# Attention stage of a conv-attention kernel: row maxima from three bf16 products with two heads per array pass, and denominators spread by DMA

## Chip, cores and metric

The kernel runs on one core of one Trainium2 chip. The metric is the device time of one execution in microseconds (us); the time shown is the median of three timed runs. TensorE is called PE here, VectorE DVE, ScalarE ACT, GpSimd POOL and SyncE SP.

## What is computed

The input `x` is 2 x 96 x 256 x 256 (float32). It is group-normalized; then comes a block of window attention and a convolutional MLP, another group normalization, and a clustering block. The part that matters here is the window attention: overlapping windows of 16 x 16 pixels at a step of 14, 19 x 19 = 361 of them per image, 256 tokens each, 4 heads with 16 channels for q and k and 24 for v.

```python
y = _layernorm(tok, norm1_w, norm1_b)
q = (y @ wq).reshape(b * n, ps * ps, HEADS, hd_q).transpose(0, 2, 1, 3)
k = (y @ wk).reshape(b * n, ps * ps, HEADS, hd_q).transpose(0, 2, 1, 3)
v = (y @ wv).reshape(b * n, ps * ps, HEADS, hd_v).transpose(0, 2, 1, 3)
scores = jnp.einsum('bhnd,bhmd->bhnm', q, k) / jnp.sqrt(jnp.float32(hd_q))
attn = jax.nn.softmax(scores, axis=-1)
out = jnp.einsum('bhnm,bhmd->bhnd', attn, v)
...
tok = out @ wproj + tok
...
y = _gelu(y @ fc1_w + fc1_b)
dw = jax.lax.conv_general_dilated(ymap, dw_w, window_strides=(1, 1), padding=((2, 2), (2, 2)), ...)
```

The windows' results are added at their places and halved where two overlap. After that come a layer norm, the first linear layer to 192 channels with GELU (stage expand), a 5 x 5 depthwise convolution with GELU that is added (stage conv), and the second linear layer (stage contract).

## The kernel before

The program is a chain of stages: stats, norm1, attend, expand, conv, contract, affine, cluster. Each has a block in which the five engines run their own instruction streams and wait on semaphores; `after(eng, s, per, t, k)` waits until semaphore `s` has reached `t * per + k`. `pipeline` calls a `step(t, m, has)` for each step, some of them ahead of the first and behind the last window, and `m` is the buffer of window `t`. The order inside a step is written by hand, engine by engine, and an engine works strictly in that order.

In `stage_attend` a step handles one window position of both images at once (T2 = 512 columns), so there are NP = 361 windows. Different parts of a step belong to different windows:

- PE multiplies the staged pixels of window t+2 by `wqk` (L535). ACT casts the result to bf16 (`parts` 0, L601), DVE subtracts that from it (`rest`, L683), ACT casts the rest (`parts` 1, L608), and POOL subtracts again (`parts` 2, L747). So q and k lie in three bf16 parts, 64 rows each.
- SP waits for the last part (L464) and stacks the parts with twelve DMAs of 64 rows (L468 to L471): six rows of 16 partitions in `qs` and six in `ks`, chosen so that one product over 96 partitions adds the six leading products of parts.
- `s_unit` (L483) makes the scores of window t, query rows on partitions: eight units of two matmuls (L487) into one bank of `psS` each, two banks in turn. `reduce` (L660) takes the maxima of each unit on DVE (L665).
- The negative maxima, in two bf16 parts, are transposed by PE (L524) and copied to `nmt` (L674). ACT issues one DMA that puts them as two more rows, 96 and 97, into `qs` (L595); `ks` has ones there.
- `t_unit` (L492) makes the transposed scores of window t-1 less their maxima (L497, over 98 partitions), after a wait for that DMA. ACT takes the exponentials (L588).
- `pv` (L502) multiplies them by v (L509), which carries a column of ones per head, so row 24 of each head's 32 in `psO` is the denominator. ACT copies `psO` to `os_` (L605).
- A matmul with the constant `denom` (L549) spreads the denominators over each head's 32 rows. ACT takes the exponential of the negative logarithm (L614, L616), DVE multiplies (L693), PE projects with `wp` (L573), ACT copies to `pw` (L623) and POOL adds that to the strip `av` (L765, L766).

In `stage_expand` SP stores the 192 channels to `hidden` in DRAM (L945). In `stage_conv` SP loads a channel (L1115) with four small DMAs for its taps (L1117) and stores the channel's result (L1123).

Of the kernel before, what the change touches and what calls it, by code (L numbers as in the profile page):

```python
# [18 lines left out]
F32 = mybir.dt.float32  # L19
# [38 lines left out]
def constants():  # L58
# [11 lines left out]
    denom = np.zeros((P, P), np.float32)  # L70
    for h in range(HEADS):
        denom[h * VW + DV, h * VW:(h + 1) * VW] = 1.0
    onecols = np.zeros((1, P), np.float32)
    onecols[0, DV::VW] = 1.0
# [5 lines left out]
    return dict(c_pairs=pairs, c_fold=fold, c_batch=batch, c_same=same, c_headc=headc, c_first=first, c_ident=ident, c_groups=groups, c_centre=centre, c_mean=mean, c_denom=denom, c_onecols=onecols)  # L80
# [123 lines left out]
def stage_affine(nc, e, gain, shift, tag):  # L204

    NT = HW // T
    with ExitStack() as ctx:
# [6 lines left out]
        std = sb("std", [C, B])  # L214
        pm = ctx.enter_context(nc.psum_tensor(f"{tag}_pm", [C, 2, T], F32))
        done = ctx.enter_context(nc.semaphore(f"{tag}_done"))
        rooted = ctx.enter_context(nc.semaphore(f"{tag}_rooted"))
        summed = ctx.enter_context(nc.semaphore(f"{tag}_summed"))
        block = ctx.enter_context(nc.Block())

# [18 lines left out]
        @block.tensor  # L239
        def _(pe):  # L240
            pe.wait_ge(done, 2)
            nc.tensor.matmul(pm[:, 0, 0:B], e.groups[:], mv[:, :, 0], start=True, stop=True).then_inc(summed, 1)
            pe.wait_ge(done, 6)
            nc.tensor.matmul(pm[:, 1, 0:B], e.groups[:], spread[:], start=True, stop=True).then_inc(summed, 1)
# [132 lines left out]
def stage_attend(nc, e):  # L377
# [15 lines left out]
    KQ = 6 * DQ  # L393
    KM = KQ + 2
    U = 4
    SC = PS * W
    with ExitStack() as ctx:
# [4 lines left out]
        def sem(name):  # L402
# [8 lines left out]
        w_in = sb("w_in", [C, 2 * QK + C])  # L411
        n1w, n1b = sb("n1w", [C, 1]), sb("n1b", [C, 1])
        denom = sb("denom", [P, P])
# [12 lines left out]
        rcp = sb("rcp", [P, T2])  # L426
        pw = sb("pw", [C, T2])
        psS = ctx.enter_context(nc.psum_tensor("at_psS", [P, 2, T], F32))
# [4 lines left out]
        w_loaded, w_done, w_bias, ready = sem("w_loaded"), sem("w_done"), sem("w_bias"), sem("ready")  # L433
        y_in, staged, a_out = sem("y_in"), sem("staged"), sem("a_out")
# [5 lines left out]
        t_mm, t_exp, pv_mm, o_sb, d_mm, d_ln, d_rcp, o_n, p_mm, p_sb, acc, fin = (  # L440
            sem(n) for n in ("t_mm", "t_exp", "pv_mm", "o_sb", "d_mm", "d_ln", "d_rcp", "o_n", "p_mm", "p_sb", "acc", "fin"))
# [7 lines left out]
        def _(sp):  # L449
            wsrc = ((w_in[:, 0:QK], a["L0_conv_wq"]), (w_in[:, QK:2 * QK], a["L0_conv_wk"]),  # L450
                    (w_in[:, 2 * QK:], a["L0_conv_wv"]), (denom[:], a["c_denom"]),
# [26 lines left out]
        def _(pe):  # L478
# [23 lines left out]
            def pv(t, m, b):  # L502
                after(pe, t_exp, 4, t, 2 * b + 2)
                if b == 0:
                    after(pe, v_sb, 1, t, 1)
                    after(pe, d_ln, 1, t)
# [1336 lines left out]
```

## Time and profile before

| | us |
|---|---|
| median of three timed runs | 9726.7 |
| lowest and highest | 9717.39 and 9735.26 |
| the profiled execution | 9715.73 |
| its span, first to last instruction | 9714.1 |
| stage attend in it | 660 to 4516 |
| stage expand | 4516 to 5665 |
| stage conv | 5665 to 6530 |

The span is what the profile shows, and the profiled execution's time holds a little more around it. Busy shares of engines are unions of their instructions. Issuing a DMA is not counted as busy: SP and the queues of ACT and POOL appear as SPq, ACTq and POOLq. Matmuls overlap, and a group's mean length is longer than the distance from one to the next; their pace is read from starts in the timeline.

### The profile page before, as it was taken

To read this page: it belongs to the slowest core of one execution; us is meant where nothing else is said; L and a number is where in the kernel's file an instruction comes from. 1 tells how busy PE (TensorE), PEld (TensorE's weight loads), DVE (VectorE), ACT (ScalarE), POOL (GpSimd) and SP (SyncE) were. 2 spreads that over 40 slices of the span, in tenths; PEclk is the share of its full clock that TensorE was granted. 3 is DMA by queue.
4 is the path that set the end of the run, shared out by engine and by line. 5 is a ranking of instruction groups with operands and counts; after the bars stand their busy time and mean duration, and the time that the engine had idled before them with its cause. 6 is when DMAs were issued, how large, how long until landed. Compare 5 with 4: busy or idle time off the path is not lost. (4 is left out here: it accounts for less than half of the span.)

```text
span 9714.1 us, 166508 instructions
## 1 busy us (share of the span) xinstructions
PE 8491.1 (87%) x47619; PEld 4250.7 (44%) x47619; DVE 6046.7 (62%) x11587; ACT 5531.9 (57%) x8674; POOL 1820.9 (19%) x2460
## 2 busy tenths in 40 slices
PE   2979999999999999996888879986766999989998
PEld 1325555555555555552322335542222555545554
DVE  6347777777777777774344446653334777757776
ACT  2976777777777777775888842221112444434444
POOL 0002333333333333332000012223332000000000
PEclk9989999999999999998999999997777999989999
DMA  7653333333333333323888889999997011111110
GB/s 270 201 173 94 115 108 101 103 113 110 102 101 113 114 101 102 109 96 99 197 197 192 197 228 306 307 290 274 285 273 208 26 52 52 39 39 52 52 52 26
DMA packets 1072225, 1376.88 MB, mean 142 GB/s; under 512 B 120994, under 2 KB 892258, under 8 KB 1053346
## 3 DMA queue, kind: packets, MB, share of 16 engines
q1 hardware_dynamic: 1029216, 1263.12, 45.2%
q0 software_dynamic: 30672, 110.12, 4.2%
q10 hardware_dynamic: 12274, 2.96, 0.1%
q8 instruction: 21, 0.34, 0.0%
q14 instruction: 42, 0.34, 0.0%
HBM read 655.98 MB, written 432.93 MB: 112 GB/s over the span
## 5 line engine op out<-in xcount | busy, mean ns | idle before, releaser
L665 DVE TENSOR_REDUCE at_mx<-at_psS 128x2 f32<-128x512 f32 x2888 | 1895.7, 688 | 378.7 <-PE at_psS L487 309.1
L588 ACT ACTIVATE at_pr<-at_psT 128x1024 f32<-128x1024 f32 x1444 | 1439.1, 1022 | 516.6 <-PE at_psT L497 516.6
L487 PE MATMUL at_psS<-at_ks,at_qs 96*128 96x256 bf16 x5776 | 997.9, 274 | 5.4 <-DMA at_ks<-at_parts 3.0
L497 PE MATMUL at_psT<-at_qs,at_ks 98*128 98x256 bf16 x5776 | 873.9, 273 | 97.4 <-DMA at_qs<-at_nmt 97.4
L1263 PE MATMUL ct_ps<-ct_zin,ct_w 96*96 96x512 f32 x1024 | 627.1, 781 | 291.2 <-DVE ct_out L1302 252.4
L1146 PE MATMUL cv_ps<-cv_hin,cv_band 128*128 128x390 f32 x2304 | 779.6, 496 | 87.5 <-POOL cv_band L1134 79.6
L487 PEld LDWEIGHTS at_psS<-at_ks,at_qs 96*128 96x128 bf16 x5776 | 506.5, 98 | 626.9 <-DVE at_mx L665 359.3
L509 PE MATMUL at_psO<-at_pr,at_vs 128*32 128x256 f32 x11552 | 773.0, 385 | 2.1 <-ACT at_pr L588 2.1
L1177 DVE TENSOR_TENSOR cv_z<-cv_d,cv_hin 64x1152 f32<-64x1152 f32 x384 | 539.4, 1405 | 315.5 <-ACT cv_d L1162 309.5
L497 PEld LDWEIGHTS at_psT<-at_qs,at_ks 98*128 98x128 bf16 x5776 | 522.4, 97 | 339.4 <-issue 281.5
L1146 PEld LDWEIGHTS cv_ps<-cv_hin,cv_band 128*128 128x128 f32 x2304 | 427.8, 190 | 439.6 <-POOL cv_band L1134 71.2
L747 POOL TENSOR_TENSOR at_parts<-at_rest,at_parts 128x512 f32 (+1 forms) x361 | 416.5, 1154 | 1082.7 <-ACT at_parts L608 1082.5
L1573 ACT ACTIVATE cl_fsq<-cl_ps_p 128x512 f32<-128x512 f32 x512 | 305.8, 597 | 543.2 <-PE cl_ps_p L1450 543.1
L1450 PE MATMUL cl_ps_p<-cl_g,cl_wft 97*128 97x512 f32 x1024 | 553.7, 624 | 44.8 <-ACT cl_g L1567 44.7
L1162 ACT ACTIVATE cv_d<-cv_ps,cv_bias 128x1170 f32<-128x1170 f32 x192 | 237.4, 1237 | 605.8 <-PE cv_ps L1146 493.6
L1276 ACT ACTIVATE ct_res<-ct_xin,ct_shift,ct_gain 96x1024 f32<-96x1024 f32 x128 | 151.7, 1232 | 755.4 <-DMA ct_ain<-attended 755.4
L1450 PE MATMUL cl_ps_p<-cl_g,cl_wvt 97*128 97x512 f32 x1024 | 577.2, 647 | 0.3
L972 PE MATMUL ex_ph<-ex_yt,ex_w1n 96*96 96x512 f32 x1024 | 516.7, 630 | 59.4 <-ACT ex_hid L1007 59.3
L1134 POOL COPY cv_band<-cv_bandr 128x256 f32<-128x256 f32 x192 | 219.3, 1142 | 1800.5 <-DMA cv_bandr<-taps_padded 1796.0
L1302 DVE TENSOR_TENSOR ct_out<-ct_ps,ct_res 96x512 f32<-96x512 f32 x256 | 159.5, 680 | 583.8 <-DMA x<-ct_out 534.2
L1263 PEld LDWEIGHTS ct_ps<-ct_zin,ct_w 96*96 96x96 f32 x1024 | 214.5, 217 | 703.6 <-issue 430.9
L509 PEld LDWEIGHTS at_psO<-at_pr,at_vs 128*32 128x32 f32 x11552 | 301.3, 109 | 485.1 <-ACT at_pr L588 282.7
(205 smaller groups left out, 14842.4 us busy)
## 6 DMA issues: line engine op xcount, KB each, us to landing
at_qs<-at_parts SPq DMA_DIRECT2D x2166, 64.0 KB, 2.5
at_ks<-at_parts SPq DMA_DIRECT2D x2166, 64.0 KB, 2.5
hidden<-ex_hid SPq DMA_DIRECT2D x144, 792.0 KB, 9.6
cv_hin<-hidden SPq DMA_DIRECT2D x192, 594.0 KB, 4.8
hidden_sum<-cv_z SPq DMA_DIRECT2D x192, 576.0 KB, 4.4
ct_zin<-hidden_sum SPq DMA_DIRECT2D x126, 768.0 KB, 15.7
at_ys<-y_normed POOLq DMA_DIRECT2D x152, 384.0 KB, 5.0
stats_xin<-x SPq DMA_DIRECT2D x24, 2048.0 KB, 7.1
```

The source lines that it names most:

```text
L487: mm = nc.tensor.matmul(psS[:, u % 2, (h % 2) * TOK:(h % 2 + 1) * TOK], qs[0:KQ, m, h, b * TOK + nt * P:b * TOK + nt * P + P], ks[0:KQ, m, ...
L497: mm = nc.tensor.matmul(psT[:, u % 2, h % 2, kt * TOK:(kt + 1) * TOK], ks[0:KM, m, h, b * TOK + kt * P:b * TOK + kt * P + P], qs[0:KM, m, ...
L509: mm = nc.tensor.matmul(psO[h * VW:(h + 1) * VW, b * TOK:(b + 1) * TOK], vs[:, m, b * 2 + kt, h * VW:(h + 1) * VW], pr[:, 2 * b + h // 2, ...
L588: nc.scalar.activation(pr[:, u].rearrange("p h k n -> p h (k n)"), psT[:, u % 2, :, :], ACT.Exp).then_inc(t_exp, 1)
L665: nc.vector.tensor_reduce(mx[:, 2 * hp:2 * hp + 2, b * 2 + nt], psS[:, u % 2, :].rearrange("p (h k) -> p h k", h=2), AX.X, ALU.max).then_i ...
L747: nc.gpsimd.tensor_tensor(part[:, 2, :], rest[:], part[:, 1, :], ALU.subtract).then_inc(qk_lo, 1)
L972: nc.tensor.matmul(ph[:, k % 2, :], w1n[:, k % 2 * C:(k % 2 + 1) * C], yt[:, o, s * T:(s + 1) * T], start=True, stop=True).then_inc(h_mm, 1)
L1146: mm = nc.tensor.matmul(ps[:, m % 2, j, 0:JN * NO].rearrange("p (k b o) -> p (k b) o", k=JN, b=B), band[:, m, sh].rearrange("p s r -> p (s ...
L1177: nc.vector.tensor_tensor(z[rows, m].rearrange("p k b w -> p (k b) w"), d[rows, m % 2].rearrange("p j (q o) -> p (j q) o", o=WB + 1)[:, :, ...
L1263: mm = nc.tensor.matmul(ps[:, s, :], w2[:, k, :], zin[:, m, k, :, s, :], start=(k == 0), stop=(k == G - 1))
L1450: nc.tensor.matmul(ps_p[:, u % 2, :], w[:, f * P:(f + 1) * P], g[:, m, h * T:(h + 1) * T], start=True, stop=True).then_inc(S["p_mm"], 1)
L1573: nc.scalar.activation(fsq[:, m, f, h * T:(h + 1) * T], ps_p[:, u % 2, :], ACT.Square).then_inc(S["f_sq"], 1)
```

## The change

- Of the six products of parts, the scores for the maxima keep three (high by high, high by middle, middle by high). They lie in 48 partitions, and two pairs of heads lie at partitions 0 and 64, so that a matmul uses 48 partitions and two heads can share a pass of the array. The other three products of a pair lie in the other pair's half, at partitions 64 and 0, and the transposed scores still use all six (with the maxima, 114 partitions, of which 16 are zero).
- For that SP issues 24 DMAs of 32 rows per window in place of twelve of 64, and the weights' channel order changes.
- A unit of scores is now four matmuls into both banks of `psS`, and one maximum over both; there are four units per window in place of eight, and each waits for the maximum before it.
- The matmul with `denom` is gone. Four DMAs on SP spread the denominator rows of `os_` to the tile `rb`; ACT's logarithm and exponential work on `rb`, one window later than before, and so do the multiplication, the projection and the adding (LAG 6 in place of 5).
- The DMA of the maxima moves from ACT to SP. The cast of the rest moves from ACT to POOL.
- `hidden` is laid out by slab, so expand stores longer runs, and conv loads nine runs per partition in place of one. Conv's store moves from SP to ACT. The group matrix is loaded in the affine stage in place of the start; `w_in` shares memory with `pw`.

```diff
-    KQ = 6 * DQ
+    HALF = P // 2
+    KS3 = 3 * DQ
+    KQ = HALF + KS3
     KM = KQ + 2
+    LEAD, REST = ((0, 0), (0, 1), (1, 0)), ((1, 1), (0, 2), (2, 0))
@@ SP @@
             def step(t, m, has):
-                n = (m + 2) % U
+                n, l = (m + 2) % U, (m - 1) % U
+                if has(t - 1):
+                    after(sp, nmt_sb, 1, t - 1, 1)
+                    sp.dma_start(qs[KQ:KM, l, :, :], nmt[:, :]).then_inc(maxrow[l], 16)
+                if has(t - 2):
+                    after(sp, o_sb, 1, t - 2, 1)
+                    for h in range(HEADS):
+                        sp.dma_start(rb[h * VW:(h + 1) * VW, :],
+                                     os_[h * VW + DV:h * VW + DV + 1, :].unsqueeze(1).to_broadcast([1, VW, T2])).then_inc(spread, 16)
                 if has(t + 2):
                     after(sp, qk_lo, 1, t + 2, 1)
                     sp.nop().then_inc(e.passed, 1)
                     after(sp, t_mm, 4, t - 1)
-                    for row, part in enumerate((0, 0, 0, 1, 1, 2)):
-                        sp.dma_start(qs[row * DQ:(row + 1) * DQ, n],
-                                     parts[0:QK, n % 2, part, :]).then_inc(stacked[n], 16)
-                    for row, part in enumerate((0, 1, 2, 0, 1, 0)):
-                        sp.dma_start(ks[row * DQ:(row + 1) * DQ, n],
-                                     parts[QK:2 * QK, n % 2, part, :]).then_inc(stacked[n], 16)
-            pipeline(sp, NP, U, 2, 0, step)
+                    for pair in range(2):
+                        two, mine = slice(2 * pair, 2 * pair + 2), slice(pair * QK // 2, (pair + 1) * QK // 2)
+                        its = slice(QK + pair * QK // 2, QK + (pair + 1) * QK // 2)
+                        for row, (pq, pk) in enumerate(LEAD):
+                            at = slice(HALF * pair + row * DQ, HALF * pair + (row + 1) * DQ)
+                            sp.dma_start(qs[at, n, two, :], parts[mine, n % 2, pq, :]).then_inc(stacked[n], 16)
+                            sp.dma_start(ks[at, n, two, :], parts[its, n % 2, pk, :]).then_inc(stacked[n], 16)
+                        for row, (pq, pk) in enumerate(REST):
+                            at = slice(HALF * (1 - pair) + row * DQ, HALF * (1 - pair) + (row + 1) * DQ)
+                            sp.dma_start(qs[at, n, two, :], parts[mine, n % 2, pq, :]).then_inc(stacked[n], 16)
+                            sp.dma_start(ks[at, n, two, :], parts[its, n % 2, pk, :]).then_inc(stacked[n], 16)
+            pipeline(sp, NP, U, 2, 2, step)
@@ PE @@
             def s_unit(t, m, u):
-                b, nt, hp = u // 4, u // 2 % 2, u % 2
-                after(pe, s_max, 8, t, u - 1)
-                for h in (2 * hp, 2 * hp + 1):
-                    mm = nc.tensor.matmul(psS[:, u % 2, (h % 2) * TOK:(h % 2 + 1) * TOK],
-                                          qs[0:KQ, m, h, b * TOK + nt * P:b * TOK + nt * P + P],
-                                          ks[0:KQ, m, h, b * TOK:(b + 1) * TOK], start=True, stop=True)
+                b, hh = u // 2, u % 2
+                after(pe, s_max, 4, t, u)
+                for nt in range(2):
+                    for pair in range(2):
+                        rows, h = slice(HALF * pair, HALF * pair + KS3), 2 * pair + hh
+                        mm = nc.tensor.matmul(psS[:, pair, nt * TOK:(nt + 1) * TOK],
+                                              qs[rows, m, h, b * TOK + nt * P:b * TOK + nt * P + P],
+                                              ks[rows, m, h, b * TOK:(b + 1) * TOK], start=True, stop=True)
                 mm.then_inc(s_mm, 1)
...
-                if has(t - 2):
-                    after(pe, o_sb, 1, t - 2, 1)
-                    nc.tensor.matmul(psO[:], denom[:], os_[:], start=True, stop=True).then_inc(d_mm, 1)
...
+                    pe.wait_ge(maxrow[l], stack_count(t - 1, l, U) * 16)
+                    t_unit(t - 1, l, 0)
+                if has(t):
+                    s_unit(t, m, 2)
@@ ACT @@
-                    nc.scalar.dma_start(qs[KQ:KM, l, :, :], nmt[:, :]).then_inc(maxrow[l], 16)
+                if has(t - 3):
+                    after(act, spread, HEADS * 16, t - 3, HEADS * 16)
+                    nc.scalar.activation(rb[:], rb[:], ACT.Ln).then_inc(d_ln, 1)
+                    after(act, d_ln, 1, t - 3, 1)
+                    nc.scalar.activation(rb[:], rb[:], ACT.Exp, scale=-1.0).then_inc(d_rcp, 1)
...
-                    nc.scalar.copy(parts[:, n % 2, 1, :], rest[:]).then_inc(qk_mid, 1)
@@ DVE @@
-                nc.vector.tensor_reduce(mx[:, 2 * hp:2 * hp + 2, b * 2 + nt], psS[:, u % 2, :].rearrange("p (h k) -> p h k", h=2),
-                                        AX.X, ALU.max).then_inc(s_max, 1)
+                nc.vector.tensor_reduce(mx[:].rearrange("p (a k) g -> p a k g", a=2)[:, :, hh, 2 * b:2 * b + 2],
+                                        psS[:].rearrange("p a (n k) -> p a n k", n=2), AX.X, ALU.max).then_inc(s_max, 1)
@@ POOL @@
+                nc.gpsimd.tensor_copy(part[:, 1, :], rest[:]).then_inc(qk_mid, 1)
                 after(pool, qk_mid, 1, p, 1)
                 nc.gpsimd.tensor_tensor(part[:, 2, :], rest[:], part[:, 1, :], ALU.subtract).then_inc(qk_lo, 1)
@@ expand, conv, build @@
-                            sp.dma_start(hid6[g, :, :, r:r + RW, k, :],
-                                         hid[:, o, g].rearrange("c s r b w -> c s r (b w)")).then_inc(stored[o], 16)
+                            sp.dma_start(hid6[g, :, k, :, r * B * PW:(r + RW) * B * PW],
+                                         hid[:, o, g].rearrange("c s r b w -> c s (r b w)")).then_inc(stored[o], 16)
...
-                    sp.dma_start(hin[:, m].rearrange("p k b w -> p (k b w)"), hid3[bass.ds(c, 1)].squeeze(0)).then_inc(loaded[m], 16)
+                    sp.dma_start(hin[:, m].rearrange("p k b w -> p k (b w)"), hid3[bass.ds(c, 1)].squeeze(0)).then_inc(loaded[m], 16)
...
-                    sp.dma_start(z3[bass.ds(t - 1, 1)].squeeze(0), z[:, o].rearrange("p k b w -> p k (b w)")).then_inc(stored[o], 16)
...
+                    nc.scalar.dma_start(z3[bass.ds(t - 1, 1)].squeeze(0), z[:, o].rearrange("p k b w -> p k (b w)")).then_inc(stored[o], 16)
...
-    e.hid = dram("hidden", (MLP, PH, RS, NS, B * PW))
+    e.hid = dram("hidden", (MLP, NS, PH, RS, B * PW))
```

## Rows read from the trace of the kernel before

**Rows 1.** The page's first part: busy us (share of the span) and instructions per engine.

```profile
PE 8491.1 (87%) x47619; PEld 4250.7 (44%) x47619; DVE 6046.7 (62%) x11587; ACT 5531.9 (57%) x8674; POOL 1820.9 (19%) x2460
```

**Rows 2.** Busy time by stretch: attend, expand, conv, contract; last three: clock, DMA share, GB/s.

```profile
660.00:4516.00 3856.00, 3584.29 (x28521) 1993.38 (x28521) 2772.05 (x5067) 2648.42 (x3611) 1312.56 (x2200) 0.98 0.33 103
4516.00:5665.00 1149.00, 968.08 (x2056) 332.50 (x2056) 461.28 (x516) 995.01 (x1408) 0.00 (x0) 0.95 0.80 189
5665.00:6530.00 865.00, 779.64 (x2304) 427.77 (x2304) 544.46 (x405) 238.73 (x193) 219.30 (x192) 0.98 0.99 297
6530.00:7446.00 916.00, 627.13 (x1024) 214.47 (x1024) 317.89 (x514) 151.72 (x128) 288.87 (x64) 0.74 1.02 275
```

**Rows 3.** The same view, middle of attention: PE, PEld, DVE, ACT, POOL, clock, DMA share.

```profile
1000.00:4000.00 3000.00, 2869.66 (x22917) 1596.38 (x22916) 2210.34 (x4063) 2127.38 (x2901) 1044.94 (x1774) 1.00 0.34 107
```

**Rows 4.** Waits of PE, 1000 to 4000: who for whom, us in total, times, longest.

```profile
PE at_psT L497 <- DMA at_qs<-at_nmt: 81.8, 112, 1.7
PE at_psM L573 <- DVE at_rcp L693: 48.4, 290, 0.4
```

**Rows 5.** Waits of SP's queue, same stretch and columns.

```profile
SPq L464 <- POOL at_parts L747: 638.6, 290, 4.0
SPq L468 <- PE at_psT L497: 13.6, 23, 0.6
```

**Rows 6.** Timeline of SP in one window: start, us, line, what, count.

```profile
2522.95 3.73 SPq L468 DMA_DIRECT2D at_qs<-at_parts  x6
2526.73 3.87 SPq L471 DMA_DIRECT2D at_ks<-at_parts  x6
```

**Rows 7.** The stack DMAs' lines, 1000 to 4000: ns min/median/max, and landing.

```profile
L468 SPq DMA_DIRECT2D at_qs<-at_parts x1740: 547/594/617, 1005.4 to 3997.4; - x194
DMA to landing us min/median/max: 2.4/2.5/2.6
...
L471 SPq DMA_DIRECT2D at_ks<-at_parts x1742: 593/594/1487, 999.7 to 4000.0; - x194
```

**Rows 8.** Timeline of SP at the start of attention.

```profile
662.59 0.43 SPq L455 DMA_DIRECT2D at_n1w<-L_conv_norm_w  x1
663.06 0.43 SPq L455 DMA_DIRECT2D at_n1b<-L_conv_norm_b  x1
663.53 1.61 SPq L458 DMA_DIRECT2D at_wp<-L_conv_wproj  x4
709.27 3.89 SPq L468 DMA_DIRECT2D at_qs<-at_parts  x6
```

**Rows 9.** The line of the maxima's DMA, 1000 to 4000: ns min/median/max.

```profile
L595 ACTq DMA_DIRECT2D at_qs<-at_nmt x291: 620/621/642, 1000.2 to 3998.9; - x146
```

**Rows 10.** Timeline of PE in one window, four groups in a row.

```profile
2509.80 0.61 PE L487 MATMUL at_psS<-at_ks,at_qs 96*128 96x256 bf16 x4
2510.25 0.60 PE L497 MATMUL at_psT<-at_qs,at_ks 98*128 98x256 bf16 x4
2510.69 1.02 PE L549 MATMUL at_psO<-at_os,at_denom 128*128 128x512 f32 x2
2511.55 0.38 PE L487 MATMUL at_psS<-at_ks,at_qs 96*128 96x256 bf16 x2
```

**Rows 11.** Groups by line, 1000 to 4000: busy us, mean ns, idle before and releaser.

```profile
L665 DVE TENSOR_REDUCE at_mx<-at_psS 128x2 f32<-128x512 f32 x2322 | 1524.2, 688 | 304.2 <-PE at_psS L487 247.7
L487 PE MATMUL at_psS<-at_ks,at_qs 96*128 96x256 bf16 x4645 | 799.8, 274 | 0.0
L747 POOL TENSOR_TENSOR at_parts<-at_rest,at_parts 128x512 f32 x290 | 334.5, 1154 | 823.4 <-ACT at_parts L608 823.2
```

**Rows 12.** SP's wait ahead of each window's stack DMAs, whole trace: first and last start.

```profile
L464 SPq EVENT_SEMAPHORE  x361: 17/17/17, 709.2 to 4421.9; - x181
```

**Rows 13.** Waits of ACT in expand: us in total, times, longest.

```profile
ACT ex_sq L1014 <- PE ex_pc L978: 113.6, 199, 67.7
ACT ex_hid L1007 <- PE ex_ph L972: 68.7, 331, 1.0
```

**Rows 14.** Conv's tap loads on SP: ns min/median/max.

```profile
L1117 SPq DMA_DIRECT2D cv_bandr<-taps_padded x768: 316/326/1182, 5679.2 to 6511.7; - x192
```

More of the change, by code:

```diff
@@ L79, in constants @@
     first = np.broadcast_to(np.arange(NC1, 0, -1, dtype=np.float32), (P, 64, NC1)).copy()
-    return dict(c_pairs=pairs, c_fold=fold, c_batch=batch, c_same=same, c_headc=headc, c_first=first, c_ident=ident, c_groups=groups, c_centre=centre, c_mean=mean, c_denom=denom, c_onecols=onecols)
+    return dict(c_pairs=pairs, c_fold=fold, c_batch=batch, c_same=same, c_headc=headc, c_first=first, c_ident=ident, c_groups=groups, c_centre=centre, c_mean=mean)
 class Env:
@@ L240, in _ @@
         def _(pe):
+            pe.wait_ge(known, 16)
             pe.wait_ge(done, 2)
[L242 removed]
+            nc.tensor.matmul(pm[:, 0, 0:B], groups[:], mv[:, :, 0], start=True, stop=True).then_inc(summed, 1)
             pe.wait_ge(done, 6)
[L244 removed]
+            nc.tensor.matmul(pm[:, 1, 0:B], groups[:], spread[:], start=True, stop=True).then_inc(summed, 1)
         @block.scalar
@@ L572, in step @@
                         after(pe, nmt_sb, 1, min(t, NP))
+                        if has(t - 4):
+                            after(pe, p_sb, 1, t - 4, 1)
                     nc.tensor.matmul(psM[0:C, :], wp[:], rcp[:], start=True, stop=True).then_inc(p_mm, 1)
@@ L575, in step @@
                     pv(t - 1, l, 0)
-                if has(t - 1):
                     t_unit(t - 1, l, 3)
-            pipeline(pe, NP, U, 2, 2, step)
+            pipeline(pe, NP, U, 2, 3, step)
         @block.scalar
@@ L683, in step @@
                     nc.vector.tensor_tensor(rest[:], psM[:], parts[:, n % 2, 0, :], ALU.subtract).then_inc(qk_rest, 1)
+                if has(t - 3):
+                    after(dve, d_rcp, 1, t - 3, 1)
+                    after(dve, p_mm, 1, t - 3)
+                    nc.vector.tensor_tensor(rcp[:], os_[:], rb[:], ALU.mult).then_inc(o_n, 1)
                 if has(t):
-                    for u in range(3, 6):
-                        reduce(t, u)
+                    reduce(t, 1)
                 if has(t + 2):
@@ L1119, in step @@
                                              [[PH, RS], [TQ * PH, 2], [1, RS * PH]])).then_inc(loaded[m], 16)
-                if has(t - 1):
-                    o = (m - 1) % U
-                    after(sp, added, 2, t)
-                    sp.dma_start(z3[bass.ds(t - 1, 1)].squeeze(0), z[:, o].rearrange("p k b w -> p k (b w)")).then_inc(stored[o], 16)
-            pipeline(sp, MLP, U, U, 1, step)
-            for m in range(U):
-                sp.wait_ge(stored[m], 16 * (MLP // U))
+            pipeline(sp, MLP, U, U, 0, step)
         @block.gpsimd
```

133 lines of the change are left out of this document (58 added, 75 removed).

## The prediction

> **What bounds the kernel now.** I read the page's first part first, the busy time by engine: PE is busy 87% of the span [rows 1], so by this view alone PE is the engine to relieve. The table of stages says where that matters: attention takes 3856 us (660 to 4516), expand 1149, conv 865, and PE's granted clock is 0.98 in attention [rows 2]. In the middle of that stage PE is busy 2870 of 3000 us [rows 3]. 290 windows run there (the projection, once per window, waits 290 times [rows 4]): one window costs 10.34 us, and PE works 9.9 us of it. VectorE (2210 us) and ScalarE (2127 us) have a quarter to spare. PE's own waits are short: 82 us for the maxima's DMA and 48 us for the normalized values [rows 4], 0.45 us per window together.
>
> The engine that no busy share shows is SP, since issuing is not counted as busy. Its waits are 638.6 + 13.6 us in these windows [rows 5], 2.25 us each. So SP is occupied 8.09 us of 10.34, and all it does there is issue twelve DMAs. The rows of one window show them back to back: six for qs, whose first starts at 2522.95, then six for ks from 2526.73 [rows 6]: 3.78 us for six starts, 0.63 us from one to the next. The median length is 594 ns in both groups [rows 7]. Twelve starts are 7.56 us; the remaining 0.53 us per window is the handling of waits and the few issues that take up to 1.49 us. SP is 78% occupied.
>
> **The change, part by part.**
>
> **SP, the part that decides.** Twelve DMAs of 64 rows become 24 of 32 rows (two head pairs, six rows of parts, q and k). Four more spread the denominators from one row to 32, and the maxima's DMA moves here from ScalarE's queue: 29 per window in place of 12. The trace has no issue of exactly the new shape, so I bound it. From above: today's stack DMAs, 0.63 us, or 8.09 / 12 = 0.674 us with all overheads scaled; they are the same kind of move (SBUF to SBUF, rows of 1 KB regrouped on the way). From below: plain loads that follow one another start 0.47 us apart (662.59, 663.06, 663.53 [rows 8]), and the four short loads of wp take 1.61 us, 0.40 us each [rows 8]. What size does is told by the maxima's DMA: 32 rows, 8 KB, regrouped too, and 621 ns [rows 9]. Half the rows and an eighth of the bytes do not make it cheaper, so I take 0.63 us for the 24 (15.12 us) and 0.62 + 0.04 = 0.66 us for the maxima. The spread keeps 32 rows on both sides and lies between the plain and the regrouped kind, 0.47 to 0.63; I take 0.55, four are 2.20 us. With the 0.53 us of before: 18.5 us per window, against 10.34 now. Ends: 28 x 0.47 + 0.66 + 0.53 = 14.35 us, and 28 x 0.674 + 0.66 + 0.53 = 20.06 us.
>
> How much of it hides? Today the issuing hides behind PE; nothing is long enough to hide 18.5 us. The maxima's DMA is now queued behind the 24 of the step before, and PE cannot start the transposed scores of a window without it. So PE waits once per step for SP, does its tail and the next step's head, and stands at the same wait again. SP itself should hardly wait. What it needs in a step (nmt, os, the split parts) hangs on PE work that the previous maxima released: 2.5 us of landing [rows 7], at most PE's 8.15 us (below), then the copy, the subtraction and two GpSimd passes, some 0.6 + 0.7 + 2 x 1.15 us (the last by GpSimd's subtraction [rows 11]): 14.3 us, less than 18.5.
>
> The rows show SP's issuing at 78% of a window while the DMA engines are 34% busy [rows 3, 5]. The Trainium skill's page DMA: Bandwidth & Descriptors, section "Issuing engines are not separate DMA queues", speaks against my step: the sequencer time that starting a DMA takes is, it says, usually small relative to the DMA itself. By it 29 issues would cost nothing and the time would be the third rival's; by the rows they cost 18.5 us.
>
> **PE, VectorE, ScalarE, GpSimd.** The denominators' matmul goes: it starts at 2510.69 and its successor at 2511.55 [rows 10], 0.86 us. The sixteen score matmuls start 0.11 us apart (four from 2509.80 to 2510.25 [rows 10]); two at a time they save 0.88 us. So PE's 9.9 us become 8.15. VectorE has four maxima of 1024 columns for eight of 512 at 688 ns [rows 11]: 0 to -0.7 us. ScalarE loses the cast and the issue of the maxima; GpSimd gains the cast, bounded by its 1154 ns subtraction on the same tile [rows 11], and is only 35% busy [rows 3]. A unit of scores now takes both banks, so PE waits for each maximum; other PE work stands between. All this is worth 1.74 us per window while PE binds, and nothing once SP does; it is covered by the 8 us by which SP is longer.
>
> **Attention's sum.** The first stack DMA goes out at 709.27 [rows 8], 48.5 us after the stage's first load. The last window's issues start at 4421.9 [rows 12] and take 8 us, so 86 us follow them to the end at 4516; one more step of lag adds some 9. 361 x 18.5 + 48.5 + 95 = 6822 us against 3856: +2966 us.
>
> **Expand and conv.** Storing hidden by slab makes runs of 2112 B of runs of 528 B; loading it then makes nine runs of 528 B of one of 4752 B. Expand is bound by ScalarE, 995 of 1149 us busy [rows 2], which waits for PE, not for transfers [rows 13]. I take -20 us, ends -60 and 0. Conv keeps the DMA engines full, 0.99, at 297 GB/s, 300 if wholly full; expand's mix with its 528 B runs gets 189 at 0.80, 236 if full [rows 2]. A channel's load of 608 kB at 236 in place of 300 costs 0.55 us, times 192 is +105 us. On the other side PE is busy 780 of conv's 865 us [rows 2]: some 40 us to gain, if the store's move to ScalarE's queue lets transfers overlap better. I take +40. The group matrix's load moves beside the aggregation of the affine stage: 0.
>
> **Sum.** 2966 - 20 + 40 = +2986 us. The profiled execution took 9715.7 us (span 9714.1), 11 us under the median of three, 9726.7. So 12702 us for a run like the profiled one, and 12710 against the median.
>
> **The rivals.**
>
> First, fewer rows make an issue cheaper and 0.47 us is right: 14.35 us per window, 361 x 14.35 + 143.5 = 5324, +1468, 11215 us with the other stages. For it: the plain loads. Against: the 32-row DMA at 621 ns.
>
> Second, 0.40 us as for wp: 12.4 us per window, 10510 us; towards 0.33 us it meets today's time, and this is where "same" lies.
>
> Third, the other side: SP does not bind. It decides from 28c + 1.19 < 10.34, an issue under 0.33 us. Then PE's 8.15 us with today's 0.45 us of waits are the window: 361 x 8.6 + 143.5 = 3248, -608 + 20, 9140 us. For it: the tap loads of conv, 326 ns each by their own length [rows 14]. Against: every regrouped move. The Trainium skill's page TensorEngine Tiling (Array Packing), section "Key Properties", says that a change of tiling mode drains the array. By the rows a drain is at most a matmul's length less its spacing, 0.274 [rows 11] - 0.11 us; eight changes per window are 1.3 us, which would leave 9.9 us per window and about 9600 us.
>
> Fourth, slower still: PE, idle for some 8 us at a time, is granted the 1.2 GHz level. Contract shows the like: PE 627 of 916 us busy, granted clock 0.74 [rows 2]. PE's 8.15 us would be 16.3, and with 2.5 us of landing and some 1.7 us of waits for a maximum and an exponential PE's loop is 20.5 us, longer than SP's 18.5: 13440 us.
>
> **How the numbers follow.** Forecast 0.72, first rival 0.12, second 0.04, third 0.06, fourth 0.06. The range takes in the forecast with its ends (14.35 and 20.06 us: 11215 and 13275) and so the first rival: 11150 to 13280. Faster by over 0.2% (about what a measurement can tell from no change) 0.06, same 0.02, slower 0.92.
>
> **What would show it.** In SP's rows: 24 stack DMAs of about 0.6 us without gaps, hardly a wait for GpSimd. PE waiting for the maxima's DMA some 8 us per window, near 3000 us in all; PE's busy share in attention about half and its clock lower. Attention ending near 7480 us, conv at some 4.6 us per channel. I am wrong if a 32-row issue takes under 0.5 us, if SP's rows show gaps, or if attention ends before 6000 us.

## The result, and the profile after

The changed kernel takes 14106.8 us (median of four runs, 14100.8 to 14114.4) against 9731.0 us for the kernel before beside it: a ratio of 1.4497, 95% interval 1.4472 to 1.4522. The forecast of 12710 us had the direction and the cause, but the time lies 827 us above the range's upper end.

The table of stages of the changed kernel (attend, expand, conv, contract; columns as in [rows 2]):

```profile
659.60:8916.30 8256.70, 4361.97 (x27799) 1794.50 (x27799) 2660.33 (x3625) 2487.84 (x3250) 1611.32 (x2561) 0.67 0.40 60
8916.30:10039.00 1122.70, 941.58 (x2056) 323.10 (x2056) 461.57 (x516) 993.40 (x1408) 0.00 (x0) 0.98 0.69 194
10039.00:10894.00 855.00, 775.11 (x2304) 430.26 (x2304) 553.29 (x406) 238.74 (x193) 187.94 (x192) 0.98 1.07 301
10894.00:11845.00 951.00, 621.04 (x1024) 213.25 (x1024) 318.43 (x515) 152.23 (x129) 289.02 (x64) 0.73 1.02 265
```

Against [rows 2] attention grew by 4401 us, expand lost 26, conv lost 10 and contract gained 35. Their sum, +4400, is all of the difference of the two profiled executions (14114.4 - 9715.7 = 4398.7). In attention PE is busy 4362 of 8257 us and its granted clock has gone from 0.98 to 0.67, a mean between its two levels (1.2 GHz is 0.5, 2.4 GHz is 1.0).

What ends the windows stands in SP's timeline. One window, from the last stack DMA of the one before to the next maxima's DMA:

```profile
4019.87 0.60 SPq L490 DMA_DIRECT2D at_ks<-at_parts  x1
4020.99 0.66 SPq L470 DMA_DIRECT2D at_qs<-at_nmt  x1
4021.76 3.18 SPq L474 DMA_DIRECT2D at_rb<-at_os  x4
4025.27 2.01 SPq L485 DMA_DIRECT2D at_qs<-at_parts  x1
4027.32 1.87 SPq L486 DMA_DIRECT2D at_ks<-at_parts  x1
4029.33 0.57 SPq L485 DMA_DIRECT2D at_qs<-at_parts  x1
4029.95 0.59 SPq L486 DMA_DIRECT2D at_ks<-at_parts  x1
...
4041.99 0.59 SPq L489 DMA_DIRECT2D at_qs<-at_parts  x1
4042.63 0.59 SPq L490 DMA_DIRECT2D at_ks<-at_parts  x1
4043.33 0.66 SPq L470 DMA_DIRECT2D at_qs<-at_nmt  x1
```

From one L470 to the next it is 22.34 us: 0.77 for the maxima, 3.51 until the four spreads are out, 4.06 for the first two stack DMAs, 13.95 for the other 22 (0.634 each), and 0.05. Inside this window SP is never without an issue for longer than 0.33 us. (The 0.5 us ahead of 4020.99 is the jump at the end of the loop, once in four windows; with it the mean window is 22.5 us.) SP's waits from 660 to 8900 (who for whom, us in total, times, longest) say the same:

```profile
SPq L485 <- PE at_psT L517: 161.7, 357, 0.6
SPq L478 <- POOL at_parts L752: 53.9, 1, 53.9
SPq L474 <- ACT at_os L617: 14.9, 3, 8.8
SPq L470 <- DVE at_nmt L679: 10.7, 2, 6.4
```

The first row, 0.45 us per window, is hardly a wait. What SP asks for there is the transposed scores of the window before, and PE had done those when it came to stand at 4013.30 (4023.01 - 9.71 in PE's rows below). The row counts a later step of the same semaphore, which falls into SP's long issue at 4025.27. That leaves some 80 us in the whole stage. In [rows 5] SP waited 2.20 us of each window for GpSimd; here one such wait is left in the whole stage. The other side of it is the page's costliest group, the transposed scores (busy, mean ns, idle before and releaser):

```profile
L517 PE MATMUL at_psT<-at_qs,at_ks 114*128 114x256 bf16 x5776 | 1374.5, 387 | 3369.3 <-DMA at_qs<-at_nmt 3367.2
```

PE stands 3367 us, 9.3 us per window, for the maxima's DMA, where the same wait was 81.8 us in 290 windows before [rows 4]. PE's timeline shows one window's work, its first and last group, and the wait behind it:

```profile
4023.01 1.03 PE L517 MATMUL at_psT<-at_qs,at_ks 114*128 114x256 bf16 x4 [9.71 <-DMA at_qs<-at_nmt]
...
4035.50 1.13 PE L562 MATMUL at_psM<-at_wv,at_xw 97*128 97x128 f32 x8 [0.54 <-DVE at_rest L685]
4045.37 1.03 PE L517 MATMUL at_psT<-at_qs,at_ks 114*128 114x256 bf16 x4 [8.75 <-DMA at_qs<-at_nmt]
```

From 4023.01 to 4036.63 PE works, 13.6 us with small gaps; then it stands until the next maxima have landed.

### The profile page after: what moved, and what is told of

Same layout as the page of the kernel before. It is cut to its first block and busy times, and to the rows that moved or that the text cites. A ratio compares the mean times of both kernels' runs of the same rounds, so it can differ in the third digit from the quotient of the medians.

```text
span 14112.8 us, 167241 instructions
## 1 busy us (share of the span) xinstructions
PE 9232.1 (65%) x46897; PEld 4045.0 (29%) x46897; DVE 5943.6 (42%) x10145; ACT 5369.0 (38%) x8313; POOL 2088.5 (15%) x2821
## 5 line engine op out<-in xcount | busy, mean ns | idle before, releaser
L517 PE MATMUL at_psT<-at_qs,at_ks 114*128 114x256 bf16 x5776 | 1374.5, 387 | 3369.3 <-DMA at_qs<-at_nmt 3367.2
L670 DVE TENSOR_REDUCE at_mx<-at_psS 128x4 f32<-128x1024 f32 x1444 | 1765.4, 1223 | 3846.0 <-PE at_psS L507 3824.8
L517 PEld LDWEIGHTS at_psT<-at_qs,at_ks 114*128 114x128 bf16 x5776 | 593.8, 125 | 4104.7 <-issue 3919.9
L529 PE MATMUL at_psO<-at_pr,at_vs 128*32 128x256 f32 x11552 | 974.1, 466 | 3.3 <-ACT at_pr L598 3.3
L770 POOL TENSOR_TENSOR at_av<-at_av,at_pw 96x64 f32 (+1 forms) x342 | 134.8, 394 | 5033.0 <-ACT at_pw L625 5033.0
L507 PE MATMUL at_psS<-at_ks,at_qs 48*128 48x256 bf16 x5776 | 722.4, 340 | 146.1 <-DVE at_mx L670 131.6
L584 PE MATMUL at_psM<-at_rcp,at_wp 128*96 128x512 f32 x722 | 689.9, 1059 | 13.4 <-DVE at_rcp L689 13.4
L679 DVE COPY at_nmt<-at_psM 32x128 bf16<-32x128 bf16 x361 | 76.6, 212 | 1242.1 <-PE at_psM L543 1242.1
L562 PE MATMUL at_psM<-at_wv,at_xw 97*128 97x128 f32 x2888 | 411.4, 286 | 202.1 <-DVE at_rest L685 202.1
L750 POOL CAST at_parts<-at_rest 128x512 f32 (+1 forms) x361 | 293.8, 814 | 1104.8 <-DVE at_rest L685 1093.9
```

The source lines that it names most:

```text
L507: mm = nc.tensor.matmul(psS[:, pair, nt * TOK:(nt + 1) * TOK], qs[rows, m, h, b * TOK + nt * P:b * TOK + nt * P + P], ks[rows, m, h, b * T ...
L517: mm = nc.tensor.matmul(psT[:, u % 2, h % 2, kt * TOK:(kt + 1) * TOK], ks[0:KM, m, h, b * TOK + kt * P:b * TOK + kt * P + P], qs[0:KM, m, ...
L529: mm = nc.tensor.matmul(psO[h * VW:(h + 1) * VW, b * TOK:(b + 1) * TOK], vs[:, m, b * 2 + kt, h * VW:(h + 1) * VW], pr[:, 2 * b + h // 2, ...
L584: nc.tensor.matmul(psM[0:C, :], wp[:], rcp[:], start=True, stop=True).then_inc(p_mm, 1)
L670: nc.vector.tensor_reduce(mx[:].rearrange("p (a k) g -> p a k g", a=2)[:, :, hh, 2 * b:2 * b + 2], psS[:].rearrange("p a (n k) -> p a n k" ...
```

## The experiments

For each run the mean window is worked out from attention's length in its trace: (length - 143.5) / 361, the 143.5 us being the prediction's fixed part; the distance from window to window in the traces agrees within 0.1 us. A run told of without an interval is one execution. The changed kernel's is (8256.7 - 143.5) / 361 = 22.47 us.

Theory S: SP's issuing sets the window. Its rivals: PE's loop at a low clock sets it (P, in some of the expectations C), or the order of the queues, a wait behind a long queue (Q). A second question runs through it: what the spread costs, since the first two stack DMAs behind it took 2.01 and 1.87 us, not 0.59.

### The number of issues

**b_split24** is the kernel before with each stack DMA cut into two of 32 rows, and nothing else:

```diff
-  sp.dma_start(qs[row * DQ:(row + 1) * DQ, n],
-               parts[0:QK, n % 2, part, :]).then_inc(stacked[n], 16)
+  for x in range(2):
+      d, q = slice(row * DQ + x * DQ // 2, row * DQ + (x + 1) * DQ // 2), slice(x * QK // 2, (x + 1) * QK // 2)
+      sp.dma_start(qs[d, n], parts[q, n % 2, part, :]).then_inc(stacked[n], 16)
...
```

> The kernel before with each of its twelve stack DMAs cut in two of 32 rows, and nothing else. Theory S: SP needs 24 x 0.634 + 0.53 = 15.75 us per window against 10.34, and the time is about 11680 us. Rival B (bytes, not the number, set it): 9730 us.

Measured: 12375.6 us (before beside it: 9721.7), a window of 17.57 us. The timeline has the issues back to back:

```profile
4001.28 8.53 SPq L474 DMA_DIRECT2D at_ks<-at_parts  x12
4010.47 8.55 SPq L470 DMA_DIRECT2D at_qs<-at_parts  x12
4019.06 1.39 SPq L474 DMA_DIRECT2D at_ks<-at_parts  x2
```

From 4010.47 to 4019.06 it is 0.716 us from one to the next. Twelve more issues alone, with the same bytes and PE's work untouched, cost 2654 us. S holds in kind; its number was 700 us short, because a DMA that ends in 8 partitions cost 0.716 us and not 0.63. Half the rows made an issue dearer here, not cheaper.

**a_twelve** goes the other way: the changed kernel with 12 stack DMAs. The two images share an array pass in place of two pairs of heads, so one DMA of 64 source rows serves both halves:

```diff
-  for pair in range(2):
-      two, mine = slice(2 * pair, 2 * pair + 2), slice(pair * QK // 2, (pair + 1) * QK // 2)
...
+  for g in range(2):
+      for row in range(3):
+          at = slice(HALF * g + row * DQ, HALF * g + (row + 1) * DQ)
...
+              sp.dma_start(dst[at, n], images(rows, n % 2, *two)).then_inc(stacked[n], 16)
```

> The changed kernel with its 24 stack DMAs folded to 12: the two images, not two pairs of heads, share an array pass, so that each DMA carries 64 source rows and two images in turn; the spread of the denominators, the maxima's DMA on SP and the rest stay. Theory S (SP's issuing, 0.634 us for each stack DMA, plus 6.2 us for the spread, sets the window): 12 x 0.634 = 7.6 us less of 22.4, 14.8 us per window, 361 x 7.6 = 2747 us less of 14107, about 11360 us. Theory P (PE's loop at its low clock, 20.5 us in the prediction's fourth rival, stands right behind SP): at most 2 us per window come back, 13400 us or more.

Measured: 11539.9 us, 2567 us less, window 15.40. That is theory S, whose number was 2747: the missing 180 us are 0.5 us per window. About half of them are in SP's rows behind the spread, where now a third stack DMA takes longer than 0.59 us (0.90 us in the mean of the windows from 1500 to 4300):

```profile
4005.84 2.06 SPq L490 DMA_DIRECT2D at_qs<-at_parts  x1
4007.95 1.93 SPq L490 DMA_DIRECT2D at_ks<-at_parts  x1
4009.92 0.84 SPq L490 DMA_DIRECT2D at_qs<-at_parts  x1
```

Taking the 12 issues out gives back 2567 of the 4376 us by which the change is slower. (What the parts cost doesn't add up to 4376, since SP had 2.25 us of waits in each window before, which took in the first of the new work.) The rule that the prediction cited, that starting a DMA usually takes little beside the DMA itself (the Trainium skill, DMA: Bandwidth & Descriptors, section "Issuing engines are not separate DMA queues"), does not hold here: by it these two runs would have taken their parents' times, and they differ from them by (17.57 - 10.34) / 12 = 0.60 and (22.47 - 15.40) / 12 = 0.59 us of window for each issue.

### The spread of the denominators

**a_nospread** leaves the four DMAs out; ScalarE reads `os_` in their place.

```diff
...
-  after(act, spread, HEADS * 16, t - 3, HEADS * 16)
-  nc.scalar.activation(rb[:], rb[:], ACT.Ln).then_inc(d_ln, 1)
+  after(act, o_sb, 1, t - 3, 1)
+  nc.scalar.activation(rb[:], os_[:], ACT.Square).then_inc(d_ln, 1)
```

> The changed kernel without the four spread DMAs; ScalarE takes a square of os_ itself into rb, so the denominators are left out. Theory S: SP loses the stretch from the first spread to the first stack DMA (3.5 us) and the 2.65 us by which two stack issues are longer than 0.63 us: a window of 16.2 us, 11870 us in all. Rival C: the spread is in no loop of PE, so 13900 or more.

Measured: 11927.5 us, window 16.43. The prediction's sum without its 2.20 us for the spread is 16.31. So all of the miss is in the spread: 22.47 - 16.43 = 6.04 us per window, 2.7 times the 2.20 us.

**a_rows** keeps four DMAs of the same 64 KB and the same destinations, but each reads 32 different rows and not one row 32 times (and a square stands for the logarithm).

```diff
-  sp.dma_start(rb[h * VW:(h + 1) * VW, :],
-               os_[h * VW + DV:h * VW + DV + 1, :].unsqueeze(1).to_broadcast([1, VW, T2])).then_inc(spread, 16)
+  sp.dma_start(rb[h * VW:(h + 1) * VW, :], os_[h * VW:(h + 1) * VW, :]).then_inc(spread, 16)
...
```

> The changed kernel, but each of the four spread DMAs copies 32 different rows of os_ to rb in place of one row 32 times: same number, same bytes, same queue, same waits. The denominators are then wrong, and the logarithm is a square so that the values stay finite. Theory S (SP binds, and reading one partition 32 times holds its queue up): the spread costs four plain starts, some 2.6 us, and the two long stack issues behind it go; a window falls from 22.4 to about 18.9 us, the time from 14107 to about 12820 us. Rival B (the spread's bytes or its number cost it): no change, 14100. Rival C (PE's loop at the low clock binds): no change, 14100.

Measured: 12837.5 us, window 18.93. This is nearly the forecast's 18.5 us and its 12710. In its timeline the four issues and what stands between them and the next take 2.70 us, and the issues behind the spread are as short as all others:

```profile
4011.91 2.44 SPq L474 DMA_DIRECT2D at_rb<-at_os  x4
4014.61 0.58 SPq L484 DMA_DIRECT2D at_qs<-at_parts  x1
4015.24 0.58 SPq L485 DMA_DIRECT2D at_ks<-at_parts  x1
```

Landing shows the difference (DMA to landing, min/median/max). The first row is the spread of the changed kernel, the second that of a_rows:

```profile
DMA to landing us min/median/max: 4.6/5.8/7.4
```

```profile
DMA to landing us min/median/max: 1.9/2.0/2.0
```

Same bytes, same destinations: 5.8 us from one partition, 2.0 us from 32. Reading one row 32 times costs 22.47 - 18.93 = 3.54 us of SP's time per window, 1269 us in all.

**a_one_spread** brings the same reads in one DMA, with the four rows in its outermost dimension:

```diff
-  for h in range(HEADS):
-      sp.dma_start(rb[h * VW:(h + 1) * VW, :],
-                   os_[h * VW + DV:h * VW + DV + 1, :].unsqueeze(1).to_broadcast([1, VW, T2])).then_inc(spread, 16)
+  sp.dma_start(rb[:],
+               os_[DV::VW, :].unsqueeze(1).to_broadcast([HEADS, VW, T2])).then_inc(spread, 16)
...
```

> The changed kernel with the four spread DMAs put into one, which reads the four denominator rows 32 times each: the same 256 KB from the same four partitions, one issue in place of four. Theory I (the price is in the issues, 3.2 us for four, and only the 2.65 us by which the two stack DMAs behind them are late is the transfer's): three issues less, 1.9 to 2.5 us per window, 13200 to 13420 us. Theory D (the price is the transfer: while the four rows are being read so often the queue takes nothing more, however many issues bring it): less than 1 us per window, 13750 to 14110 us, with the issues behind the spread late by as much more as the spread's own issue is shorter.

Measured: 13449.7 us, window 20.56; 30 us outside theory I's numbers, and far below D's. Three issues fewer save 1.91 us per window, 0.64 each. But the hold-up stays, so it is the transfer's:

```profile
4000.17 0.62 SPq L473 DMA_DIRECT2D at_rb<-at_os  x1
4001.05 0.61 SPq L484 DMA_DIRECT2D at_qs<-at_parts  x1
4001.72 2.21 SPq L485 DMA_DIRECT2D at_ks<-at_parts  x1
4003.98 2.34 SPq L484 DMA_DIRECT2D at_qs<-at_parts  x1
4006.36 0.59 SPq L485 DMA_DIRECT2D at_ks<-at_parts  x1
```

Two stack DMAs are still held up, by 3.4 us together. In the changed kernel it is the same 3.4 us: 2.7 for its two stack DMAs, and 0.7 for the last of its four spread issues, which is held already:

```profile
4023.64 1.31 SPq L474 DMA_DIRECT2D at_rb<-at_os  x1
```

So four issues cost 0.63 us each, like all others, and the transfer costs 3.4 us beside them.

**a_spread_act** issues the four from ScalarE's queue, right behind the copy of `psO`.

```diff
-  after(sp, o_sb, 1, t - 2, 1)
-  for h in range(HEADS):
-      sp.dma_start(rb[h * VW:(h + 1) * VW, :],
...
   nc.scalar.copy(os_[:], psO[:]).then_inc(o_sb, 1)
+  after(act, o_sb, 1, t - 2, 1)
+  for h in range(HEADS):
+      nc.scalar.dma_start(rb[h * VW:(h + 1) * VW, :],
...
```

> The changed kernel with the four spread DMAs issued from ScalarE's queue, right behind the copy to os_, in place of SP's. Theory S, if only SP's own queue is held: as without the spread, some 16.2 us per window and 11900 us. Theory S2, if the 16 DMA engines that both queues share are held: stack DMAs stay slow behind the spread, 18 to 19 us per window, 12500 to 12900 us. Rival C: 14100.

Measured: 13392.2 us, window 20.50: both numbers missed. S falls; S2 has the kind right, and its size is 500 us short. ScalarE's row (start, us) and SP's, beside it:

```profile
4004.10 4.09 ACTq L615 DMA_DIRECT2D at_rb<-at_os  x4
```

```profile
4005.89 0.58 SPq L480 DMA_DIRECT2D at_qs<-at_parts  x1
4006.52 2.60 SPq L481 DMA_DIRECT2D at_ks<-at_parts  x1
4009.17 1.54 SPq L480 DMA_DIRECT2D at_qs<-at_parts  x1
4010.75 1.63 SPq L481 DMA_DIRECT2D at_ks<-at_parts  x1
4012.42 0.59 SPq L480 DMA_DIRECT2D at_qs<-at_parts  x1
```

SP no longer issues the spread, but three of its stack DMAs are held up by 4.0 us together while it is in transit. So the hold-up is not a matter of one queue's order: DMAs of another queue delay SP's issues as well.

### The order of the queues, and PE's clock

**a_maxrow_act** gives the maxima's DMA back to ScalarE's queue, so that it no longer stands behind the 24.

```diff
-  after(sp, nmt_sb, 1, t - 1, 1)
-  sp.dma_start(qs[KQ:KM, l, :, :], nmt[:, :]).then_inc(maxrow[l], 16)
...
+  after(act, nmt_sb, 1, t - 1, 1)
+  nc.scalar.dma_start(qs[KQ:KM, l, :, :], nmt[:, :]).then_inc(maxrow[l], 16)
```

> The changed kernel with the maxima's DMA back on ScalarE's queue. Theory S: only SP's issue of it goes, 0.76 us of 22.4 per window, so some 13830 us. Rival Q (the place of the maxima behind the 24 in SP's order is what costs, since PE waits for them): PE is released about 10 us earlier in each window and the time falls by 2000 us or more.

Measured: 14047.7 us, window 22.28. PE's long wait stands at the maxima's DMA, yet taking it out of SP's queue is worth 0.19 us per window: theory Q falls. The wait is where the lack of SP's time appears, not its cause. S's 13830 is 218 us lower, so most of the 0.72 us taken from SP came back. The trace shows where: SP is held up longer by the spread, 4.1 us per window in the mean against 3.6 in the changed kernel (what its issues of over 0.8 us take beyond 0.595 us). In 74 of 357 windows, which are longer than 23 us, it is held for about 5 us or more, as here, already among the four spread issues that took 3.18 us in the changed kernel:

```profile
3106.20 7.10 SPq L471 DMA_DIRECT2D at_rb<-at_os  x4
```

Why the other queue's DMA lengthens the hold-up is not shown.

**a_warm** and **a_warm2** fill PE's wait with matmuls that nobody reads, 72 over 48 partitions (rows 0 to KS3) and 28 over 112 (rows 0 to KQ, shown).

```diff
+  if has(t) and has(t - 2):
+      after(pe, t_exp, 4, t - 1, -1)
+      for k in range(WARM):
+          nc.tensor.matmul(psT[:, 0, 0, 0:TOK], ks[0:KQ, m, 0, 0:P], qs[0:KQ, m, 0, 0:TOK], start=True, stop=True)
   pe.wait_ge(maxrow[l], stack_count(t - 1, l, U) * 16)
```

> The changed kernel with 72 idle matmuls (48 x 128 by 48 x 256, bf16) on PE ahead of its wait for the maxima, so that PE does not stand still there and is granted 2.4 GHz for the work behind the wait; nothing else is changed and the results are overwritten. Theory S (SP binds): the granted clock rises well above 0.6 and the time stays within 1% of 14107 us. Rival C (PE's loop at the low clock binds): PE's work behind the wait gets up to twice as fast and the time falls by 1000 us or more.

> The changed kernel with 28 matmuls of 112 partitions and 256 columns that nobody reads, ahead of PE's wait for the maxima's DMA, where PE stands idle for some 9 us per window: about 3 to 6 us of work in the gap. Theory S (SP sets the window; PE's clock is of no matter): within 1% of 14107 us, 13960 to 14250, whatever the granted clock does. Theory P (the 1.2 GHz level decides): the clock rises from 0.67 and the window falls by 1 us or more, 13750 us or less.

a_warm took 15328.1 us: the added matmuls kept PE busy 959 of 1000 us, the granted clock stayed at 0.65, and PE itself became the bound. Both theories' numbers were missed, and the run settles nothing about the changed kernel. a_warm2 took 14129.0 us with a window of 22.46. The two kernels' rows of the table of stretches:

```profile
5000.00:6000.00 1000.00, 959.44 (x5707) 537.74 (x5705) 279.58 (x384) 264.63 (x345) 167.90 (x270) 0.65 0.35 53
```

```profile
2000.00:7000.00 5000.00, 3360.74 (x23317) 1693.38 (x23315) 1620.35 (x2220) 1527.40 (x1998) 984.15 (x1583) 0.77 0.41 61
```

In a_warm2 the clock rose from 0.67 to 0.77 and the time did not move (+0.2% for one run). PE's clock fell, but it does not set the end. That the waiting is what lowers it is not shown: in a_warm PE hardly stands still and is granted no more. The prediction's fourth rival comes out nearest to the measured time and is wrong nevertheless: PE's loop is not 20.5 us: in the timeline above it is 2.0 us from the maxima's issue to PE's start and 13.6 us of work, and SP's time fills the rest.

### What the rest of the change does

**b_layout** has the attention of before and all the other stages of the changed kernel.

> The kernel before with the changed stages other than attention: hidden by slab, conv's store on ScalarE's queue, the group matrix loaded in the affine stage. From the stages of the changed kernel's trace: expand -26, conv -10, contract +35 us, together no difference or some 10 us slower, if contract's loss comes from the layout; 9690 us, if it came from the attention.

Measured: a ratio of 1.0005 (0.999 to 1.0019) to the kernel before. Contract is as slow there as in the changed kernel:

```profile
6541.00:7485.00 944.00, 621.91 (x1024) 213.05 (x1024) 317.68 (x514) 151.73 (x128) 288.84 (x64) 0.73 1.02 267
```

Its DMAs move the same bytes at 267 GB/s (265 in the changed kernel) where they ran at 275 [rows 2], and nothing of contract's own transfers was edited. It comes with the new layout of the other stages; by what way was not tested.

**best1** is b_layout with the scores for the maxima of the changed kernel, but 12 stack DMAs (as in a_twelve), the denominators' matmul and the maxima's DMA on ScalarE kept. It asks what the change is worth to PE where SP doesn't pay for it. **b_twobank** takes the pairing out of that again and keeps the two-bank maxima (96 partitions, all six products, stacked as before):

```diff
...
-  rows = slice(HALF * b, HALF * b + KS3)
   mm = nc.tensor.matmul(psS[:, b, nt * TOK:(nt + 1) * TOK],
-                        qs[rows, m, u, b * TOK + nt * P:b * TOK + nt * P + P],
-                        ks[rows, m, u, b * TOK:(b + 1) * TOK], start=True, stop=True)
+                        qs[0:KQ, m, u, b * TOK + nt * P:b * TOK + nt * P + P],
+                        ks[0:KQ, m, u, b * TOK:(b + 1) * TOK], start=True, stop=True)
```

> The stages as in the run beside, and an attention that keeps the denominators' matmul and the maxima's DMA on ScalarE, but makes the row maxima from three products with two images (not two pairs of heads) per pass of the array, and maxima over both banks. One DMA then serves all four heads and both images, with the images' parts at a stride, so SP issues twelve per window as before. Theory S: SP (12 issues, 8 to 9 us) and PE (9.9 less 0.88 us, and 0.45 us of waits) are both under 10.34, so about 9.4 us per window and 9390 us. Rival M (array passes in half height drain PE at each change): 1.3 us per window more, 10.3 to 10.7 us and 9720 to 9860.

> The kernel before (with the changed kernel's other stages) and only the two-bank maxima: four scores of all six products over 96 partitions into both banks, one maximum of 1024 columns, four units per window, each waiting for the maximum before it. Against the kernel that also pairs two images per array pass (9849 us) it undoes the pairing alone. Theory P (pairing saves half a pass each, 16 x 0.11 / 2 = 0.88 us per window, and the two-bank order eats that and more): 361 x 0.88 = 318 us above 9849, 10120 to 10200. Theory Q (pairing saves hardly anything, as PE's busy time per window fell by only 0.09 us; the loss is the two banks'): 9840 to 9900. Theory R (the loss of 1% comes from the pairing itself, 48 partitions at a time): no loss without it, 9730 to 9790.

Measured: best1 9848.8 us, a ratio of 1.0102 (1.0083 to 1.0122) to the kernel before; b_twobank 9856.9 us, 1.0101 (1.0075 to 1.0127). The same stretch as [rows 3], best1 and then b_twobank:

```profile
1000.00:4000.00 3000.00, 2747.35 (x22094) 1248.21 (x22091) 2028.91 (x2795) 2053.43 (x2797) 1006.13 (x1709) 0.99 0.35 103
```

```profile
1000.00:4000.00 3000.00, 2839.52 (x22069) 1503.34 (x22068) 2026.21 (x2795) 2079.28 (x2792) 1005.23 (x1704) 1.00 0.33 103
```

best1 came out in rival M's numbers, but not for M's reason: b_twobank has no passes in half height and loses the same 1%. Theory Q of b_twobank holds for the time. Its reason, that pairing saves hardly anything, does not. The score matmuls' groups, best1 and then b_twobank (busy, mean ns, idle before):

```profile
L502 PE MATMUL at_psS<-at_ks,at_qs 48*128 48x256 bf16 x4476 | 441.7, 276 | 0.0
L492 PE MATMUL at_psS<-at_ks,at_qs 96*128 96x256 bf16 x4468 | 682.2, 275 | 3.4
```

Pairing takes 240 us off these groups in some 280 windows, 0.86 us each, where 0.88 were expected. Of that, 92 us are left in PE's busy time as a whole, and PE stands idle 92 us longer; nothing of it reaches the window. In an order in which PE does not wait for each maximum the pairing was not run. The two-bank maxima cost the whole 1%: the maxima became cheaper together, 4 x 1223 ns for 8 x 688 per window by their groups, but a unit's four matmuls and its maximum now take turns (b_twobank):

```profile
L662 DVE TENSOR_REDUCE at_mx<-at_psS 128x4 f32<-128x1024 f32 x1118 | 1367.1, 1223 | 444.8 <-PE at_psS L492 428.8
```

VectorE waits 429 us for the scores, 248 in [rows 11]. Which of the waits that grew ends the window was not separated. None of these versions beats the kernel before.

## Why the prediction was off

- **SP decides: right.** Its waits shrank to 241 us in 361 windows, of which 162 are hardly waits, PE's for the maxima's DMA grew to 3367 (predicted near 3000), and the issues' number alone moves the time by thousands of us both ways (b_split24, a_twelve).
- **24 x 0.63 us: right.** 0.634 from start to start, 592 ns median. That neither half the rows nor half the bytes make an issue cheaper was read correctly from [rows 7, 9]. The maxima took 0.77 for 0.66, the overhead 0.05 in the window shown for 0.53 (most of it now stands with the spread's 3.51).
- **Four spreads at 0.55 us: the step that failed.** It took 2.20 us for the spread; the window shown has 3.51 + 4.06 - 2 x 0.634 = 6.30, and leaving it out gave 6.04. The prediction priced the four as issues, bounded from [rows 8] and the stack DMAs, and let the transfer itself cost SP nothing. Two things were missed: the transfer reads one row 32 times and takes 5.8 us to land, and while it is under way SP's following issues are held. The 3.83 us by which the window shown exceeds the forecast are +4.10 spread, +0.11 maxima, +0.10 stack, -0.48 overhead. Of the 4.10, 0.33 are the price of four issues (0.63 us, not 0.55), 3.42 the hold-up, and 0.35 the handling of waits around the spread. Attention missed by 8257 - 6822 = 1435 us, the whole miss of 1397 and a little more. No row of attention before has a DMA that reads one partition over and over, so the upper end of 0.63 us was not a bound of the unknown: the range covered the price of an issue and left out that of the transfer.
- **Hardly hidden: right.** No gap of note in SP's rows, and the order of the queues is worth 59 us (a_maxrow_act, one execution).
- **PE's 8.15 us: wrong in part, without effect here.** The 0.88 us of pairing are there in the score matmuls' own time (0.86 us, best1 against b_twobank), but none of it reaches the window, and the unit over both banks, priced at nothing, costs 1% where SP doesn't bind. No run shows the third rival's 9140 or 9600 us: best1, the nearest, keeps the denominators' matmul (0.86 us a window) and takes 9848.8. The drain of the array that the prediction weighed (the Trainium skill, TensorEngine Tiling (Array Packing), section "Key Properties") would be one way to lose a part of the pairing's gain; no run here shows it by itself.
- **Expand -20, conv +40, contract 0.** Expand was -26. Conv was -10: it moves 301 GB/s [rows 2: 297], so its 528 B runs did not lower the rate as expand's mix suggested. Contract's +35 was not foreseen. Together -1 for +20: the layout is neutral, as b_layout shows.

## What to carry to other kernels

Count the DMAs that a queue must issue per step before counting engines' work: here each move within SBUF cost 0.6 to 0.7 us, whether it held 8, 32 or 64 KB, and a queue that was 78% occupied and showed in no busy share became the bound. A DMA has two prices on its queue, that of the issue and that of a transfer which holds up the issues behind it; where its source is one partition read many times, look for the second. A long wait at one DMA names where time is lacking, and only moving or removing work tells what it lacks.

## What the runs showed of the hardware

- **One partition read many times.** 64 KB out of one partition landed in 5.8 us, out of 32 in 2.0 us. In the trace's packet records (counted from them; no view prints them) a 2048 B packet of the spread took 0.65 us in the mean in the changed kernel, and about 1.07 us where 15 were in flight; in a_rows it took 0.13 us in the mean, and 0.14 where 15 were in flight.
- **The hold-up needs neither slow packets nor a high mean share of the DMA engines.** In a_one_spread nearly always three or four of the spread's packets are in flight, 0.16 us each, and the engines' mean share is no larger than a_rows' (0.26 and 0.27 in the rows below; 0.41 in the changed kernel), yet SP is held by 3.4 us. The transfer is long all the same: its packets are under way for 5.5 us in a_one_spread, 7.6 in the changed kernel and 2.3 in a_rows, where nothing is held (counted in the same way). That four and not sixteen are in flight agrees with the Trainium skill's page DMA: Bandwidth & Descriptors, section "Why a DMA increments its semaphore by 16 and not by 1", by which the sizes of the outermost dimensions, four rows at the source here, limit the number of DMA engines that one DMA uses. What the held issue waits for is not visible in the trace and stays open; that it waits for the few engines which carry the spread is not ruled out, since a mean over 16 doesn't show them.

```profile
2000.00:7000.00 5000.00, 2935.77 (x18711) 1207.51 (x18711) 1769.89 (x2429) 1671.65 (x2187) 1066.91 (x1723) 0.69 0.26 67
```

```profile
2000.00:7000.00 5000.00, 3175.80 (x20328) 1306.64 (x20328) 1925.95 (x2641) 1816.20 (x2376) 1164.48 (x1875) 0.71 0.27 72
```

- **The price of an issue depends on its shape, not on its bytes alone:** from start to start 0.634 us to 16 partitions and 0.716 us to 8, both with 32 KB, and 0.63 us to 16 partitions with 64 KB [rows 6]. It does not simply rise as the destination narrows: the maxima's issue, 8 KB to 2 partitions, takes 0.66 us by its own length, between those of the other two (0.59 and 0.67).
- **The granted clock** was 0.65 in a stretch of a_warm in which PE was busy 959 of 1000 us, and 1.00 in the kernel before with PE busy 2870 of 3000 us [rows 3]. What made the difference was not tested.
